# Top-16 cross attention: keeping the chosen probabilities by a product with marked scores, dividing behind the values

## The diff under test

GONE becomes a power of two. `select` and `norm_top` are gone. In their place GpSimd multiplies the exponentials by Sb as it stands (`product`): a chosen entry becomes its exponential times -2^120, every other one its exponential times its own score. ScalarE's copy of the transposed probabilities multiplies by 1/GONE, so that the chosen ones are back at their size and the others are some 2^-120 of theirs. The division by the sum comes after the values: GpSimd spreads the reciprocal of each head over its 8 channels (`spread_share`), TensorE transposes that, ScalarE copies it out of PSUM, and VectorE multiplies it with the values' result (`cross_norm`). The bias of the values is folded into the output's bias in the setup. The last round of MATCH_REPLACE8 now waits for the `product` that read Sb before. The lists of all five engines are reordered: parts of the work of a pair move from the start of one iteration to the end of the one before, and on VectorE `top16(1, 1)` to `top16(1, 3)` belong to iteration i2 now. Below is the core of the diff, with VectorE's list of the five.

```diff
-    GONE = -1.0e30
+    GONE = -2.0 ** 120
...
+        rcx, rcT = sb("rcx", L, 2, C), sb("rcT", C, 2, L)
...
-            def norm_top(pair, b, c):
+            def spread_share(pair, b):
+
+                pool.wait_ge(rc_ok, after(pair, 2, b + 1))
+                pool.wait_ge(pe_o2, after(pair - 1, 2, b + 1))
+                pool.sem_inc(passed, 1)
+                g.tensor_copy(rcx[:, b, :].rearrange("p (h d) -> p h d", d=D),
+                              rc[:, :, None].to_broadcast([L, NH, D])).then_inc(rcx_ok, 1)
+
+            def product(pair, b, c):
+
                 h = 4 * c
-                pool.wait_ge(rc_ok, after(pair, 2, b + 1))
-                pool.wait_ge(sel_ok, after(pair, 8, 4 * b + c + 1))
+                pool.wait_ge(rep2_ok, after(pair, 2 * NH, b * NH + h + 4))
+                pool.wait_ge(E_ok, after(pair, 8, 4 * b + c + 1))
                 pool.wait_ge(pe_pcT, after(pair - 1, 8, 4 * b + c + 1))
-                g.tensor_tensor(P[:, b, h:h + 4, :], E_[:, h:h + 4, :],
-                                rc[:, h:h + 4, None].to_broadcast([L, 4, LC]), ALU.mult).then_inc(P_ok, 1)
+                g.tensor_tensor(P[:, b, h:h + 4, :], E_[:, h:h + 4, :], Sb[:, h:h + 4, :], ALU.mult) \
+                    .then_inc(P_ok, 1)
...
+                if b == 0:
+                    dve.wait_ge(P_ok, after(pair - 1, 8, 4 + c + 1))
+                else:
+                    dve.wait_ge(P_ok, after(pair, 8, c + 1))
                 for h in hs:
                     dve.wait_ge(max2_ok, after(pair, 2 * NH, b * NH + h + 1))
                     dve.sem_inc(passed, 1)
                     v.match_replace(Sb[:, h, :], top[:, b, h, 8:16], S1[:, h % 4, :], GONE).then_inc(rep2_ok, 1)
 
-            def select(pair, b, c):
-
-                h = 4 * c
-                dve.wait_ge(rep2_ok, after(pair, 2 * NH, b * NH + h + 4))
-                dve.wait_ge(E_ok, after(pair, 8, 4 * b + c + 1))
-                v.scalar_tensor_tensor(E_[:, h:h + 4, :], Sb[:, h:h + 4, :], GONE / 2, E_[:, h:h + 4, :],
-                                       ALU.is_lt, ALU.mult).then_inc(sel_ok, 1)
-
             def softmax_sum(pair, b):
 
                 dve.wait_ge(tops_ok, after(pair, 2, b + 1))
                 v.tensor_reduce(lc[:, :], tops[:, :, :], AX.X, ALU.add).then_inc(lc_ok, 1)
                 dve.wait_ge(lc_ok, after(pair, 2, b + 1))
                 if b == 0:
-                    dve.wait_ge(P_ok, after(pair - 1, 8))
+                    dve.wait_ge(rcx_ok, after(pair - 1, 2))
                 else:
-                    dve.wait_ge(P_ok, after(pair, 8, 4))
+                    dve.wait_ge(rcx_ok, after(pair, 2, 1))
                 v.reciprocal(rc[:, :], lc[:, :]).then_inc(rc_ok, 1)
+
+            def cross_norm(pair, b):
+
+                dve.wait_ge(rcT_ok, after(pair, 2, b + 1))
+                dve.wait_ge(pe_y2, after(pair - 1, 1))
+                v.tensor_tensor(ocT[:, b, :], bank(OC_BANK[b], C, 0, L), rcT[:, b, :], ALU.mult).then_inc(ocT_ok, 1)
...
-                a.copy(pcT[:, 4 * c:4 * c + 4, :], bank(PCT_BANK[t], LC).rearrange("p (h t) -> p h t", h=4)) \
+                a.mul(pcT[:, 4 * c:4 * c + 4, :], bank(PCT_BANK[t], LC).rearrange("p (h t) -> p h t", h=4), 1.0 / GONE) \
                     .then_inc(pcT_ok, 1)
...
-            def oc_copy(j, b):
+            def shares_of_cross(j, b):
                 act.wait_ge(pe_o2, after(j, 2, b + 1))
-                a.activation(ocT[:, b, :], bank(OC_BANK[b], C, 0, L), ACT.Identity, bias=col("b_kv", 1)) \
-                    .then_inc(ocT_ok, 1)
+                act.wait_ge(ocT_ok, after(j - 1, 2, b + 1))
+                a.copy(rcT[:, b, :], bank(OC_BANK[b], C, L, 2 * L)).then_inc(rcT_ok, 1)
...
+                mm(bank(4, C, 510, 511), wco[:, :], col("b_kv", 1))
...
-                r.then_inc(pe_o2, 1)
+                pe.wait_ge(rcx_ok, after(j, 2, b + 1))
+                back_to(bank(OC_BANK[b], C, L, 2 * L), rcx[:, b, :]).then_inc(pe_o2, 1)
...
-                if 2 in live:
-                    window_shift(i2, 2)
-                    window_shift(i2, 3)
-                if 3 in live:
-                    select(i3, 0, 2)
-                    top16(i3, 1, 1)
-                if 1 in live:
-                    if live == range(2):
-                        conditions()
-                    router_max(i1)
-                if 3 in live:
-                    select(i3, 0, 3)
-                if 1 in live:
-                    router_norm(i1)
-                if 3 in live:
-                    top16(i3, 1, 2)
-                if 2 in live:
-                    window_norm(i2)
-                if 3 in live:
-                    top16(i3, 1, 3)
-                if 2 in live:
-                    x_after_window(i2)
-                if 3 in live:
-                    cross_values(i3)
-                if 2 in live:
-                    stats(xA_ok, st2_ok, mv2_ok, xA, st2, mv2, i2)
-                if 3 in live:
-                    select(i3, 1, 0)
-                    select(i3, 1, 1)
+                if 1 in live:
+                    experts(i1, 0)
+                    experts(i1, 1)
+                if 3 in live:
+                    cross_norm(i3, 0)
+                if 1 in live:
+                    residual(i1)
+                if 3 in live:
                     softmax_sum(i3, 1)
                 if 1 in live:
-                    experts(i1, 0)
-                if 3 in live:
-                    select(i3, 1, 2)
-                if 1 in live:
-                    experts(i1, 1)
-                if 3 in live:
-                    select(i3, 1, 3)
-                if 1 in live:
-                    residual(i1)
                     stats(x1_ok, st1_ok, mv1_ok, x1, st1, mv1, i1)
                 if 2 in live:
                     top16(i2, 0, 0)
+                if 3 in live:
+                    cross_norm(i3, 1)
                 if 0 in live:
                     dve.wait_ge(x0_in, after(i, 32))
                     stats(None, st0_ok, mv0_ok, x0, st0, mv0, i)
@@ -800,9 +787,7 @@
                     stats(x3_ok, st3_ok, mv3_ok, x3, st3, mv3, i3)
                 if 2 in live:
                     top16(i2, 0, 2)
-                    select(i2, 0, 0)
                     top16(i2, 0, 3)
-                    select(i2, 0, 1)
                     top16(i2, 1, 0)
                 if 0 in live:
                     prototypes_max(i)
@@ -810,12 +795,34 @@
                     window_shift(i1, 0)
                 if 0 in live:
                     prototypes_sum(i)
+                if 1 in live:
+                    window_shift(i1, 1)
+                    window_shift(i1, 2)
+                    window_shift(i1, 3)
+                if 2 in live:
+                    top16(i2, 1, 1)
+                if 0 in live:
+                    if live == range(1):
+                        conditions()
+                    router_max(i)
                 if 2 in live:
                     softmax_sum(i2, 0)
-                if 1 in live:
-                    window_shift(i1, 1)
+                if 0 in live:
+                    router_norm(i)
                 if 3 in live:
                     x_after_swiglu(i3)
+                if 1 in live:
+                    window_norm(i1)
+                if 2 in live:
+                    top16(i2, 1, 2)
+                if 1 in live:
+                    x_after_window(i1)
+                if 2 in live:
+                    cross_values(i2)
+                if 1 in live:
+                    stats(xA_ok, st2_ok, mv2_ok, xA, st2, mv2, i1)
+                if 2 in live:
+                    top16(i2, 1, 3)
```

More of the change, by code:

```diff
@@ L84, in pixart_layers_kernel @@
         modb = sb("modb", C, NM - NBK, 2)
-        bso = sb("bso", C, 1)
+        bso, bco = sb("bso", C, 1), sb("bco", C, 1)
         x0 = sb("x0", L, 2, C)
@@ L369, in body @@
                 i1, i2, i3 = i - 1, i - 2, i - 3
-                if 3 in live:
-                    x_to_B(i3)
                 if 2 in live:
-                    values_to_M(i2)
+                    values_to_B(i2)
+                    cross_keys(i2)
                 if 0 in live:
-                    load(i)
                     if live == range(1):
@@ L378, in body @@
                         bias_rows()
-                if 2 in live:
-                    values_to_B(i2)
-                if 1 in live:
-                    window_keys(i1)
+                if 3 in live:
+                    x_to_B(i3)
+                if 0 in live:
+                    load(i)
                 if 2 in live:
@@ L385, in body @@
                 if 1 in live:
-                    cross_keys(i1)
+                    window_keys(i1)
                 if 3 in live:
                     store(i3)
+                if 1 in live:
+                    values_to_M(i1)
             iterations(body)
@@ L490, in body @@
                 i1, i2, i3 = i - 1, i - 2, i - 3
-                if 1 in live:
-                    prototypes_norm(i1)
```

(184 more changed lines are left out.)

54 lines of the change are left out of this document (7 added, 47 removed).

## The program it belongs to

```python
def _topk_cross_attn(h, ctx, w_q, b_q, w_kv, b_kv, w_co, b_co):
    q = (h @ w_q + b_q).reshape(B, L, H, D)            # H = 16 heads, D = 8
    kv = (ctx @ w_kv + b_kv).reshape(B, Lc, 2, H, D)   # Lc = 120
    k, v = (kv[:, :, 0], kv[:, :, 1])
    scores = jnp.einsum('bqhd,bkhd->bhqk', q, k) / jnp.sqrt(jnp.float32(D))
    top_s, top_i = jax.lax.top_k(scores, TOPK)         # TOPK = 16
    attn = jax.nn.softmax(top_s, axis=-1)
    vg = jnp.take_along_axis(v_bh[:, :, None, :, :], top_i[..., None], axis=3)
    o = jnp.einsum('bhqk,bhqkd->bqhd', attn, vg).reshape(B, L, C)
    return o @ w_co + b_co
```

## Baseline

| | before |
|---|---|
| time, median of 3 runs | 531.0 us (530.54 to 532.93) |
| the profiled execution's own time | 534.21 us |
| its span in the trace | 532.4 us |
| TensorE busy (matmul) | 423.1 us, 79% of the span |
| VectorE busy | 407.3 us, 77% |
| ScalarE busy | 342.0 us, 64% |
| GpSimd busy | 259.1 us, 49% |

### Profiler output for the unedited kernel

One profiled execution on the slowest core, in us unless ns is written; L12 is line 12 of the kernel. 1 busy time (PEld: TensorE's weight loads), 2 busy tenths in 40 slices (PEclk: granted clock), 3 DMA queues, 4 the chain that ended last, 5 costly groups with the idle time before them and its releaser, 6 DMA issues. The chain is left out here.

```text
span 532.4 us, 12563 instructions
## 1 busy us (share of the span) xinstructions
PE 423.1 (79%) x3497; PEld 297.8 (56%) x3497; DVE 407.3 (77%) x2038; ACT 342.0 (64%) x800; POOL 259.1 (49%) x428
## 2 busy tenths in 40 slices
PE   3685668769889989998999799989988874775445
PEld 2564526545756765676567656765666544543324
DVE  1423042799989998999899989989998999498800
ACT  0424526457868877896888778877977773466223
POOL 5500200344485557555755576466637463527512
PEclk9759679998999999999999999999999998698558
DMA  8200000101010101010101010101010001000000
GB/s 249 73 1 20 7 11 14 29 22 30 3 31 21 40 2 31 22 38 2 34 22 37 2 33 22 36 13 25 23 34 10 7 22 34 20 1 20 2 0 10
DMA packets 21422, 14.01 MB, mean 26 GB/s; under 512 B 6228, under 2 KB 20874, under 8 KB 21354
## 3 DMA queue, kind: packets, MB, share of 16 engines
q1 hardware_dynamic: 17650, 9.22, 6.8%
q10 hardware_dynamic: 3112, 1.97, 1.3%
q0 software_dynamic: 592, 2.03, 1.1%
HBM read 6.06 MB, written 1.05 MB: 13 GB/s over the span
## 5 line engine op out<-in xcount | busy, mean ns | idle before, releaser
L463 POOL TENSOR_TENSOR E_<-S,top 128x480 f32<-128x480 f32 x64 | 63.7, 1000 | 73.9 <-DVE top L620 73.6
L482 POOL TENSOR_TENSOR P<-E_,rc 128x480 f32<-128x480 f32 x64 | 66.7, 1057 | 13.6 <-issue 10.6
L632 DVE MATCH_REPLACE8 Sb<-top,S 128x120 f32<-128x120 f32 x256 | 65.7, 271 | 0.0
L624 DVE MATCH_REPLACE8 S<-top,S 128x120 f32<-128x120 f32 x256 | 65.6, 269 | 0.0
L620 DVE MAX8 top<-S 128x8 f32<-128x120 f32 x256 | 53.5, 272 | 15.8 <-ACT S L934 15.8
L1191 PE MATMUL ps<-kbdc,qcT 128*128 128x480 f32 x128 | 59.7, 575 | 0.7 <-ACT qcT L1036 0.7
L628 DVE MAX8 top<-S 128x8 f32<-128x120 f32 x256 | 53.2, 272 | 0.0
L1194 PE MATMUL ps<-ident,P 128*120 128x128 f32 x256 | 42.5, 300 | 12.7 <-POOL P L482 12.2
L1194 PEld LDWEIGHTS ps<-ident,P 128*120 128x120 f32 x256 | 32.9, 151 | 27.7 <-issue 21.9
L1191 PE MATMUL ps<-kbd,q1T 128*64 128x512 f32 x128 | 35.9, 670 | 12.7 <-issue 12.7
L426 POOL TENSOR_SCALAR ln<-mv 128x2 f32<-128x2 f32 x32 | 8.6, 269 | 76.5 <-issue 70.5
(11 more groups left out here) (206 smaller groups left out, 1044.4 us busy)
## 6 DMA issues: line engine op xcount, KB each, us to landing
kbd<-k1T SPq DMA_DIRECT2D x128, 8.0 KB
kbdc<-kcT SPq DMA_DIRECT2D x128, 7.5 KB
ew<-in_L_xcond_e_w ACTq DMA_DIRECT2D x1, 1152.0 KB
xM<-xA SPq DMA_DIRECT2D x8, 128.0 KB, 2.1
xB<-xM SPq DMA_DIRECT2D x8, 128.0 KB
c<-in_ctx SPq DMA_DIRECT2D x8, 120.0 KB, 2.2
vcM<-vcA SPq DMA_DIRECT2D x8, 120.0 KB
vcB<-vcM SPq DMA_DIRECT2D x8, 120.0 KB, 2.5
```

The lines of the kernel that those rows point to most:

```text
L463: g.tensor_tensor(E_[:, h:h + 4, :], S[:, b, h:h + 4, :], top[:, b, h:h + 4, 0:1].to_broadcast([L, 4, LC]), ALU.subtract) \
L482: g.tensor_tensor(P[:, b, h:h + 4, :], E_[:, h:h + 4, :], rc[:, h:h + 4, None].to_broadcast([L, 4, LC]), ALU.mult).then_inc(P_ok, 1)
L624: v.match_replace(S1[:, h % 4, :], top[:, b, h, 0:8], S[:, b, h, :], GONE).then_inc(rep1_ok, 1)
L632: v.match_replace(Sb[:, h, :], top[:, b, h, 8:16], S1[:, h % 4, :], GONE).then_inc(rep2_ok, 1)
```

## Measured

Run time went up by 18.0%.

| | before | after |
|---|---|---|
| time, median of 4 runs | 531.1 us (530.54 to 532.93) | 627.0 us (625.82 to 627.54) |
| ratio | | 1.1796, interval 1.1763 to 1.1829 |
| span in the trace | 532.4 us | 623.9 us |
| TensorE busy (matmul) | 423.1 us | 452.9 us, 73% |
| VectorE busy | 407.3 us | 378.7 us, 61% |

The account below looks back on a forecast made before the run. VectorE was taken to set the pace at 47.66 of 50 us, the bound then passing to TensorE; 20 to 24 us over eight pairs plus 2 to 4 us in the drain made 531 less about 25, 506 us, range 489 to 523.

Parts of the forecast that it names:

- VectorE's work falls and the bound passes to TensorE, at 47 to 47.5 us an iteration: Full pipeline: VectorE falls from 47.7 to about 43 us an iteration, TensorE rises to about 46.4 and sets the pace.
- A stretch of 50 us is about one iteration, with 45.8 us of work for TensorE: Full pipeline before the change: 50 us taken as about one iteration, VectorE busy for 47.66 us and TensorE for 45.84.
- The selects are 44.6 us of VectorE's time, and without them 20 to 24 us are won over eight pairs: VectorE: 64 selects of 709 ns, 5.7 us a pair, go; iterations take 47 to 47.5 us instead of 50.
- The draining pipeline gives 2 to 4 us more: Pipeline's drain: a shorter chain from scores to probabilities, without select and the wait for the sum, may give 2 to 4 us.
- The way to the other side: VectorE's last replacements wait for GpSimd's product, 0.8 us a chunk, 6.4 us a pair: about 545 us; slower had chance 0.08.
- GpSimd has room: GpSimd: its product replaces its multiplication of 1057 ns one for one, and the engine has time to spare.

## Afterwards

### Why the prediction was wrong

It forecast 506 us and faster; the time was 627.0 us. **The main cause of the slowdown is where the new order puts the transfers of the keys and the matmuls that read them.** There are two sets of keys in an iteration, those of the window attention and those of the cross attention, and each is sixteen small transfers that SyncE issues one after the other, 11.8 us a set. The new order put the cross keys behind the output's store and both transfers of the values, in the next iteration, 38 us after they had been computed; and it asked for the window keys while their transfers were still going out. TensorE stood idle for 6.7 us twice in an iteration, 105.8 us in all in front of the two groups of matmuls (13.4 us before), and behind the two gaps looked at its granted clock was 0.53 and 0.50. With the cross keys' issue put back ahead of the store alone, the kernel took 567.35 us; with the window keys copied earlier and TensorE given other work ahead of the window scores alone, 581.03 us; with both, 520.61 us. The two moves account for 59.7, 46.0 and together 106.4 us, more than the whole loss of 96 us, with all of the new arithmetic kept.

- **VectorE's work falls and the bound passes to TensorE, at 47 to 47.5 us an iteration.** This is the step that failed. It took the busy time of the compute engines and a part of TensorE's waits for the length of the iteration, and its sum put the new order at nothing. It did not read SyncE's list, although the diff moved the cross keys there from one iteration to the next, behind waits for late results. An iteration grew from 52.0 to 66.5 us, while TensorE was busy for 42.1 and 36.4 us in two stretches of 50 and VectorE for 39.3 and 31.6.
- **A stretch of 50 us is about one iteration, with 45.8 us of work for TensorE.** The iteration was 52.0 us by the issue of the window keys, and TensorE had 47.6 us of work in it, not 45.8. So the forecast of 47 to 47.5 us lay below TensorE's work of before, to which the change adds two transposes. With the key transfers mended, the iteration was 50.85 us and the whole 10.5 us faster than before, where 25 us had been forecast.
- **The selects are 44.6 us of VectorE's time, and without them 20 to 24 us are won over eight pairs.** The kernel before with its selects left out, and nothing added, took 514.2 us, 18 us less (ratio 0.959 to 0.970); VectorE's busy time fell by 34.2 us, not 44.6, and TensorE was busy for 47.6 of 50.06 us. So the price of the selects was put too high, and the size of the gain from them alone was nearly right. But the new arithmetic in the old order took 532.0 us (ratio 0.9988 to 1.0021): what replaces the selects and the division took all of it back there. GpSimd's product of the exponentials with the marked scores is 1221 ns in that kernel, where the multiplication that it replaces was 1057. The division behind the values is a new chain: TensorE transposes the spread reciprocals, ScalarE copies them, VectorE multiplies. And VectorE's gain reappeared as waits. Which of these pieces costs how much stays open. It is not TensorE's work by itself: with six matmuls of the experts' first product left out of each pair, TensorE had 2.1 us less to do in an iteration, which became 0.4 us shorter.
- **The draining pipeline gives 2 to 4 us more.** With the new arithmetic in the old order the part behind the last issue of the window keys was 4.5 us shorter (111.0 instead of 115.5 us), about as forecast; it is all that the arithmetic won there, and the part ahead of it was 2.9 us longer (419.8 instead of 416.9 us).
- **The way to the other side: VectorE's last replacement of a chunk waits for GpSimd's product, 545 us.** The kernel did get slower, but not by this. In the changed kernel no idle time at all is recorded ahead of those replacements; the extra time sat in front of TensorE's matmuls on the keys and in the low clock behind the gaps.
- **GpSimd has room.** Right: it is busy for 42% of the span after, and for 31.8 of 50.85 us in an iteration with the keys mended.

### What to carry to other kernels

When a change reorders work, read the list of the engine that only issues transfers as closely as the others: SyncE works through its list in order here, and a transfer put behind a wait for a late result is late by that wait, however early its data was ready. Count the issue time of a set of transfers (here 11.8 us for sixteen) as a stage between the engine that writes the data and the one that reads it, and put at least that much other work between them. Take the row of a group as an upper bound of what leaving it out frees: 44.6 us in the row were 34.2 us of busy time and 18 us of the kernel's time. And do the new arithmetic and the new order as two runs: here the arithmetic won nothing by itself, the two together lost 18% by where two sets of transfers and their readers stood, and with these put right they gained 1.8%.

### What the runs showed of the hardware

- Issuing sixteen transfers of 8 KB took 11.77 us on one queue, some 0.74 us each, while the transfer engines were busy for 0.06 of the time (243.93 to 255.70 us after). The Trainium skill, "Trainium Kernel Development and Optimization", Key Constraints, says that transfers from several issuing engines share the same sixteen DMA engines, so that issuing from several saves only the issue time. Here the matmul that reads a set started 1.25 us after the end of its issue (256.95 after 255.70 us). No run here issues from two engines, so what splitting the sixteen would give is not shown.
- A gap of 6.7 us on TensorE cost more than itself: the granted clock was 0.53 and 0.50 in the 3.6 and 5.1 us behind the two gaps, and the same 3515 matmuls were busy for 452.9 us with the gaps and for 421.7 us with both sets of keys issued and asked for in time.
- On GpSimd a product of two full operands of 128x480 took 1203 ns, and one with an operand broadcast along the rows 1057 ns; a difference with such a broadcast operand took 994 ns. These are the profile's spans, which are rough on GpSimd; no run separates the operand's form from what else ran beside it.
